# A graph attention and expert kernel: scores broadcast without diagonal tiles, weight remainders moved from GpSimd to VectorE, four one-hot rows moved to ScalarE, another order of the last outputs

### What is the reference?

```python
h = layernorm(x) @ W + b_w                          # 625 x 512
e = leaky_relu((h @ a[:512])[dst] + (h @ a[512:])[src] + b_a, 0.2)
w = exp(e)
alpha = w / segment_sum(w, dst)[dst]
x = x + segment_sum(alpha[:, None] * h[src], dst)

z = layernorm(x)
leaf = leaf_probs(z, rw, rb)                        # 3 levels of sigmoids, 625 x 8
h = gelu(einsum('nd,edh->neh', z, w1) + b1)         # 8 experts, 512 -> 2048
y = einsum('neh,ehd->ned', h, w2) + b2
return x + einsum('ned,ne->nd', y, leaf)
```

### Which lines change?

- The broadcast of the scores takes `s_dst` itself, read with a stride of zero, as the stationary operand and the identity as the moving one; the diagonal tiles on VectorE are gone.
- Steps 15 to 18 have two destination rows on ScalarE instead of one.
- The graph weights are loaded into another buffer, and the loads of the first expert weights stand ahead of the wait and the small vectors. Their six high parts are made in one run on ScalarE, their six remainders on VectorE ahead of the scores instead of on GpSimd between the reciprocal roots of the second normalization.
- Step 8 of the one-hot rows stands further back on VectorE, and two of the five maxima of the exponentials stand behind the weights of blocks 1 and 2.
- The last ten outputs run in another order, and the five stores of the last 5 rows of a block are issued by ScalarE.

```diff
 GROUPS = (7, 7, 6)
-ACT_ROWS = (1, 1, 2, 2, 2, 1, 1, 0, 0) + (1,) * 10 + (0,)
+ACT_ROWS = (1, 1, 2, 2, 2, 1, 1, 0, 0) + (1,) * 6 + (2,) * 4 + (0,)
 WARM_UP = 9
...
         with ExitStack() as gnn:
-            wg_raw = w1_raw[:].rearrange("p s k n -> p (s k n)").rearrange("p (k n) -> p k n", k=DK)
+            wg_raw = xt_raw[:, :, 0:D]
             count = sb(gnn, "count", [TB, NB, 2, OW])
...
             scratch = ex_sl[:, 0, 0:D]
-            diag = ex_sl[:, 1, 0:N].rearrange("p (b n) -> p b n", b=NB)
             ones_f = sb(gnn, "ones_f", [TB, TB])
...
         scores_ready = sem("scores_ready")
-        diag_ready = sem("diag_ready")
+        score_ready = sem("score_ready")
         sbc_done = sem("sbc_done")
...
+            load_w1(0, 0)
+            load_w1(0, 1)
+            load_w2(0, 0)
             sp.wait_ge(tp_done, NB)
...
             sp.dma_start(ba_bc[:], b_a.partition_broadcast(TB)).then_inc(vec_in, 16)
-            sp.wait_ge(wg_ready, DK)
-            load_w1(0, 0)
-            load_w1(0, 1)
-            load_w2(0, 0)
             load_w2(0, 1)
...
                 sp.dma_start(out[b * TB:b * TB + WIDE, :], acc[0:WIDE, b, :]).then_inc(out_written, 16)
-                sp.dma_start(out[b * TB + WIDE:(b + 1) * TB, :], acc[WIDE:TB, b, :]).then_inc(out_written, 16)
             sp.wait_ge(out_written, 32 * NB)
...
-            def weight_lo(*pieces):
-                for m in pieces:
-                    pool.wait_ge(front_hi_ready, m + 1)
-                    pool.tensor_tensor(FRONT_LO[m], FRONT_RAW[m], FRONT_HI[m].bitcast(F32),
-                                       ALU.subtract).then_inc(front_ready, 1)
-
...
                                        ALU.mult).then_inc(shift_ready, 1)
-                if b < 3:
-                    weight_lo(2 * b, 2 * b + 1)
...
             transposed_hi(3, 4)
-            far(9, 10)
+            far(9)
             for s in range(2):
...
             act.wait_ge(w2_in[0], 16)
+            weight_hi(0, 1, 2, 3, 4, 5)
+            far(10)
             for b in range(NB):
                 h_hi_part(b)
-                if 1 <= b <= 3:
-                    weight_hi(2 * b - 2, 2 * b - 1)
                 if b < NB - 1:
...
             tile_b(E - 1, QP - 1)
+            for b in range(NB):
+                act.wait_ge(y_added, NB * E + b + 1)
+                act.dma_start(out[b * TB + WIDE:(b + 1) * TB, :], acc[WIDE:TB, b, :]).then_inc(out_written, 16)
...
                                              scalar=0.0, op0=ALU.mult, op1=ALU.add,
-                                             accum_out=s[:, b:b + 1]).then_inc(dve_seq, 1)
-                    dve.wait_ge(dve_seq, landed())
+                                             accum_out=s[:, b:b + 1]).then_inc(score_ready, 1)
+                    dve.wait_ge(score_ready, 2 * b + half + 1)
...
             one_hot_step(7)
-            graph_weight_lo(0)
-            graph_weight_lo(1)
-            one_hot_step(8)
-            graph_weight_lo(2)
-            graph_weight_lo(3)
+            for k in range(DK):
+                graph_weight_lo(k)
             for b in range(3):
                 transposed_lo(b)
+            one_hot_step(8)
             for jb in range(NB):
...
             transposed_lo(4)
+            one_hot_step(9)
+            for m in range(FRONT_PIECES):
+                dve.wait_ge(front_hi_ready, m + 1)
+                dve.tensor_tensor(FRONT_LO[m], FRONT_RAW[m], FRONT_HI[m].bitcast(F32),
+                                  ALU.subtract).then_inc(front_ready, 1)
             dve.wait_ge(vec_in, 112)
-            one_hot_step(9)
             for b in range(NB):
...
                     graph_hidden_lo(b)
-            for b in range(NB):
-                dve.tensor_scalar(diag[:, b, :], ident[0:TB, 0:TB], s_dst[:, b:b + 1], None,
-                                  ALU.mult).then_inc(diag_ready, 1)
             dve.tensor_scalar(s_src_b[:], s_src[:], ba_bc[:, 0:1], None, ALU.add).then_inc(dve_seq, 1)
...
             exp_max(2)
-            exp_max(3)
+
...
             add_upper(2, 0)
-            exp_max(4)
             for jb in range(NB):
...
                 weights(jb)
+                if jb in (1, 2):
+                    exp_max(jb + 2)
             weights_lo(NB - 1)
...
             for b in range(NB):
-                pe.wait_ge(diag_ready, b + 1)
-                m = pe.matmul(r_ps[0:TB, 1 + b // 4, (b % 4) * TB:(b % 4 + 1) * TB], ones_f[:], diag[:, b, :],
-                              start=True, stop=True)
+                pe.wait_ge(score_ready, 2 * b + 1)
+                m = pe.matmul(r_ps[0:TB, 1 + b // 4, (b % 4) * TB:(b % 4 + 1) * TB],
+                              s_dst[:, b:b + 1].to_broadcast([TB, TB]), ident[0:TB, 0:TB], start=True, stop=True)
             m.then_inc(sbc_done, 1)
...
                     step(e, q)
-            for b in range(NB):
-                for t in range(2):
-                    output(E - 1, QP - 1, t, b)
+            for t, b in ((0, 0), (0, 1), (0, 2), (0, 3), (1, 0), (0, 4), (1, 1), (1, 2), (1, 3), (1, 4)):
+                output(E - 1, QP - 1, t, b)
```

### Where does the old version spend its time?

How to read it: one execution, slowest core, us unless ns; L and a number is a source line. 1 busy time by engine, 2 the same in 40 slices (tenths; PEclk the granted TensorE clock), 3 DMA queues, 4 the chain that set the end, 5 groups by cost and what they waited for, 6 DMA issues and landing times.

```text
span 966.3 us, 14969 instructions
## 1 busy us (share of the span) xinstructions
PE 949.1 (98%) x5293; PEld 847.3 (88%) x5293; DVE 702.9 (73%) x1325; ACT 494.6 (51%) x825; POOL 14.2 (1%) x30
## 2 busy tenths in 40 slices
PE   9898999999999999999999999999999999999997
PEld 8787798888888888888888888888888888888886
DVE  8798666778677776777777867777676777776764
ACT  7373364555554555554555455455545545555551
POOL 1000400000000000000000000000000000000000
PEclk9999999999999999999999999999999999999999
DMA  4400055222222222222222222222222222223201
GB/s 101 123 1 1 1 113 149 79 73 88 88 88 87 65 74 78 87 87 87 79 73 68 84 87 87 87 70 80 67 87 87 87 87 67 80 71 87 87 22 54
DMA packets 54782, 74.06 MB, mean 77 GB/s; under 512 B 3212, under 2 KB 36108, under 8 KB 54629
## 3 DMA queue, kind: packets, MB, share of 16 engines
q1 hardware_dynamic: 54754, 73.70, 25.7%
HBM read 72.41 MB, written 1.28 MB: 76 GB/s over the span
## 4 chain that ended last, share of the span: by engine, by line
PE 87%; DVE 7%; DMA 3%; POOL 1%; issue 1%; ACT 1%; SPq 0%; ACTq 0%; DVEq 0%
PE y_ps L1057 15%; PE y_ps L1058 15%; PE y_ps L1059 15%; PE r_ps L1057 13%; PE r_ps L1059 13%; PE r_ps L1058 13%; DMA w_raw<-in_w 2%; DVE oh_src L671 2%; DVE oh_dst L675 2%; PE y_ps L1071 1%; POOL wb_lo L364 1%; PE y_ps L1154 0%; DVE ex_sl L709 0%; PE y_ps L1155 0%; PE r_ps L1162 0%
## 5 line engine op out<-in xcount | busy, mean ns | idle before, releaser
L1057 PE MATMUL y_ps<-w_hi,h_hi 128*125 128x512 f32 x640 | 252.2, 394 | 1.6 <-DVE h_lo L914 1.6
L1058 PE MATMUL y_ps<-w_lo,h_hi 128*125 128x512 f32 x640 | 251.8, 393 | 0.0
L1059 PE MATMUL y_ps<-w_hi,h_lo 128*125 128x512 f32 x640 | 251.4, 393 | 0.0
L914 DVE TENSOR_TENSOR h_lo<-g,h_hi 128x314 fp32r<-128x314 f32 (+1 forms) x192 | 114.0, 594 | 143.6 <-ACT h_hi L526 143.6
L1059 PEld LDWEIGHTS y_ps<-w_hi,h_lo 128*125 128x125 f32 x640 | 118.5, 185 | 29.9
L1057 PEld LDWEIGHTS y_ps<-w_hi,h_hi 128*125 128x125 f32 x640 | 118.8, 186 | 11.5 <-DVE h_lo L914 2.1
L1058 PEld LDWEIGHTS y_ps<-w_lo,h_hi 128*125 128x125 f32 x640 | 118.5, 185 | 9.2
L1057 PE MATMUL r_ps<-s_hi,wt_hi 128*128 128x314 f32 x372 | 114.5, 308 | 1.1 <-DVE u L992 1.1
L1059 PE MATMUL r_ps<-s_hi,wt_lo 128*128 128x314 f32 x372 | 115.1, 309 | 0.0
L1058 PE MATMUL r_ps<-s_lo,wt_hi 128*128 128x314 f32 x372 | 114.0, 306 | 0.0
L526 ACT ACTIVATE h_hi<-g 128x314 fp32r<-128x314 f32 (+1 forms) x192 | 106.5, 555 | 7.0
(11 more groups left out here) (158 smaller groups left out, 1582.3 us busy)
## 6 DMA issues: line engine op xcount, KB each, us to landing
w_raw<-in_w SPq DMA_DIRECT2D x128, 512.0 KB, 3.6
b_all<-in_b SPq DMA_DIRECT2D x1, 1920.0 KB
acc<-in_x SPq DMA_DIRECT2D x1, 1200.0 KB
out_x<-acc SPq DMA_DIRECT2D x5, 240.0 KB
w_raw<-in_w_gnn SPq DMA_DIRECT2D x1, 1024.0 KB, 11.7
xn<-in_a_vec SPq DMA_DIRECT2D x2, 240.0 KB
xn<-in_b_w SPq DMA_DIRECT2D x1, 240.0 KB
b_all<-in_b SPq DMA_DIRECT2D x1, 80.0 KB
```

Source lines behind the costliest of these rows:

```text
L914: dve.tensor_tensor(h_lo[q % 2][:, tile, cols], g[:, tile, cols], h_hi[q % 2][:, tile, cols].bitcast(F32), ALU.subtract).then_inc(h_ready, 1)
L1057: pe.matmul(out_ap, lhs[0], rhs[0], start=start, stop=False, skip_group_check=onto)
L1058: pe.matmul(out_ap, lhs[0], rhs[1], start=False, stop=False, skip_group_check=onto)
L1059: return pe.matmul(out_ap, lhs[1], rhs[0], start=False, stop=stop, skip_group_check=onto)
```

### How fast was the old version?

| | |
|---|---|
| time, median of 3 runs | 967.78 us (966.73 to 968.4) |
| profiled execution, its own time | 968.12 us |
| its span | 966.3 us |
| TensorE / VectorE / ScalarE / GpSimd busy | 949.1 / 702.9 / 494.6 / 14.2 us |
| 30 to 60 us: VectorE / ScalarE busy | 24.34 / 12.75 us |
| 60 to 80 us: TensorE / VectorE / ScalarE busy | 16.78 / 19.89 / 14.90 us |
| 100 to 115 us: TensorE / VectorE / GpSimd busy | 14.43 / 11.73 / 10.26 us |
| 160 to 950 us: TensorE busy | 790.00 us |
| 950 to 967 us: TensorE busy | 10.71 us |

### What was predicted before the run?

TensorE was taken as never idle and untouched from 160 to 950 us, gains coming from VectorE and GpSimd waits in the graph stage and the last steps: 1.3 + 2.1 + 4 + 1.6 = 9 us, so 958.8 us, range 955.5 to 963.

### Faster or slower?

Faster: a run takes 0.84% less time than it did.

The changed kernel takes 959.12 us (median of 4 runs, 957.84 to 961.63), against 967.55 us of the kernel before (966.73 to 968.4): a ratio of 0.9916, 95% interval 0.9892 to 0.994, so 8.4 us less, between 6 and 10 us by the interval. The profiled execution took 957.84 us, its span is 956.0 us against 966.3 us, so the two traces differ by 10.3 us: the traced execution of the changed kernel is the fastest of its four, and that of the kernel before, 968.12 us, is 0.6 us above its median.

The account below looks back on a forecast made before the run.

Parts of the forecast that it names:

- Early stretch: Start of the graph stage: six weight remainders fill VectorE's wait for the broadcast vectors before the first bias; 1 to 2 us gained.
- Up to the last one-hot row: Graph stage up to 80.25 us: VectorE is full, so work taken off it shortens the time; 2.1 us after the first bias.
- One-hot rows: VectorE up to 80.25 us loses five diagonal tiles (1.06 us) and four destination rows (1.1 us): 2.1 us gained.
- ScalarE, forecast to end its rows at 77.5 us: Four more rows add 4.6 us to ScalarE's old end of 72.8 us, so it finishes just ahead of VectorE.
- Second normalization: GpSimd's three remainder pairs, 7.5 us ahead of reciprocal roots, go; other engines' work hides about half: 4 us gained.
- End: Last step: three more 0.7 us outputs ahead of TensorE's wait for the hidden remainder remove it: 1.6 us gained.
- the stores: Small stores of the last outputs on the second queue: 0.3 us gained at most.
- The strongest way to slower: ScalarE's rows end after VectorE's, TensorE starves, exponentials come 4.6 us late: about 970 us; any slower outcome given 0.04.
- the two early terms: Graph stage up to the last one-hot row: 1.3 us before the first bias plus 2.1 us on VectorE after it.
- GpSimd's term: Remainder pairs taken from between the second normalization's reciprocal roots: 4 us gained of 7.5 us.

### Why was the prediction right, and where a step was not?

The forecast was 958.8 us with a range of 955.5 to 963, and 959.12 us was measured. The main cause of the outcome is shown: waits taken out of the graph stage and of the last ten outputs, while the 790 us of the experts' steps in between are nearly as before. The two largest pieces are an earlier start of TensorE's first-layer products (with VectorE's step 8 of the one-hot rows alone put back ahead of the transposed remainders, the last one-hot row ended 2.9 us later) and a second normalization without weight remainders ahead of GpSimd's roots (with them alone put back, its stage took 2.7 us more). Taken back one at a time, the order of step 8, the place of the remainders, the four rows on ScalarE and the order of the last outputs made the changed kernel slower by 3.1, 1.9, 1.6 and 1.25 us in the medians. That is 7.9 of the 8.4 us, though such losses need not add up, and every one of these medians has an interval that overlaps that of the changed kernel. Point by point:

- **Early stretch, forecast 1 to 2 us (1.3 in the sum), because VectorE's first bias is late only for the broadcast vectors and the six remainders fill that wait.** The size at the first bias is right, 39.35 to 37.91 us, by another way. The change also puts step 9 of the one-hot rows, 2 us, ahead of that wait, and the vectors' loads are issued 2.5 us earlier (27.96 us instead of 30.48), behind TensorE's earlier transposes. So of the 5.05 us of waiting 0.61 us was left to fill: without the remainders on VectorE the first bias came at 35.02 us, and they cost 2.89 us there. Only with step 8 of the one-hot rows put back, when those loads were issued at 30.28 us again, did the remainders fill a wait, and the first bias came at 37.98 us.
- **Up to the last one-hot row: VectorE is full, so what is taken off it comes through. This is the step that failed.** The forecast for this point is 1.3 + 2.1 = 3.4 us, and 3.73 us were measured (80.52 to 76.79 us). But with step 8 of the one-hot rows put back ahead of the transposed remainders, and all that was taken off VectorE still off it, the first bias stayed at 37.98 us and the last row ended at 79.68 us, 0.84 us earlier than before the change. And with the six remainders put back on GpSimd, so that VectorE was 2.89 us ahead at the scores, TensorE still broadcast the scores at 58.28 us against 58.30, and the second normalization began 0.94 us earlier. What decides there is TensorE, which has the products of the first layer and the counts of six steps to do between 27 and 59 us without a gap. The changed order on VectorE hands it the transposed blocks so that it starts at 26.69 us instead of 28.86, with a wait of 0.42 us instead of 2.67 us ahead of it. Behind the long wait the granted clock fell, to 0.70 from 28 to 32 us; it did so in all three traces that have that wait (0.70 to 0.82) and in none of the five with the short one. Of the 3.5 us by which TensorE's broadcast came earlier, 2.17 us is the start and 1.34 us this clock. The forecast did not name that moved step at all, so the fit of its 3.4 us is luck.
- **One-hot rows, forecast 2.1 us, as VectorE is full and loses five diagonal tiles and four rows.** Right in size, given the earlier TensorE. (The forecast's 80.25 us is where the last piece of its chain starts; the row ends at 80.52.) Of the 3.73 us, 1.69 us was present at the last block's bias (58.74 to 57.05) and 2.04 us was gained behind it. The 1.69 us is the 1.44 of the first bias and 0.25 us by which VectorE's second block no longer waits: before, ScalarE's first copy of `h` stood behind a load of expert weights that landed at 43 us. That load was not moved alone. With one row on ScalarE instead of two, 1.06 us came back; the 1.06 us of the diagonal tiles was not tried alone.
- **ScalarE, forecast to end its rows at 77.5 us, just ahead of VectorE.** It ended at 73.8 us. It could begin with the copy of the scores at 59.59 us instead of 63.09; the forecast added 4.6 us to its old end and left that out.
- **Second normalization, forecast 4 us of GpSimd's 7.5 us.** The mechanism is shown, the term was mis-sized: 2.72 us. From VectorE's first sum of this normalization to TensorE's first product of the experts it took 14.97 us with the pairs put back between the roots, and 12.26 us with them on VectorE. What remains in the chain of waits there is TensorE's attention up to 106 us, which the forecast named as hiding part of the 7.5 us, and ScalarE's copies behind it; together they hide 4.8 us and not about half. Against it stands 0.94 us that the remainders cost on VectorE at the start of this stage; the forecast had them as mostly free.
- **End, forecast 1.6 us by the order and at most 0.3 us by the stores.** From the last step's last sum to the end of the span it is 13.5 us before the change and 11.9 us after it; with the old order alone put back it was 13.3 us. Of the stores no gain is to be seen: from VectorE's last addition to the end it is 3.1 us before the change, 3.4 us after it, and 2.9 us with the old order and the new stores; their place was not tried alone.
- **Not in the sum: the clock.** Besides the 1.34 us above, 1.65 us of the 10.3 us between the two traces is 40 products that ran at the lower clock before the change. Idle products that held the clock up at that place left the kernel before at 967.87 us against 967.32, so this is a difference of two executions and not shown as a gain of the change. The mean clock also goes with the spread of the runs: two of the four runs of the changed kernel had 0.999 and took 957.84 and 958.25 us, two had 0.997 and took 960.0 and 961.63 us, and the two traced executions had 0.999 (changed) and 0.994 (before). This fits traces that differ by 10.3 us and medians that differ by 8.4. Where the other executions lost it has no trace; in three variants of the changed kernel the clock fell between 100 and 108 us.

A further 0.64 us came in the experts, where VectorE's wait for a weight load ended after 9.57 us instead of 10.22; nothing was tried on that.

The strongest way to slower, TensorE starving on ScalarE's rows, did not come about, with three microseconds to spare.

The sum fits better than its parts. Where the forecast has 9.0 us, in the two early terms, the second normalization and the end, the traces have 3.73 + 2.72 + 1.56 = 8.0 us: GpSimd's term was 1.3 us too large, and the two early ones came out only by the step that the forecast did not name. The traces have 2.3 us more at the 40 products and in the experts, which the forecast does not mention, and the medians 8.4 us in all.

### What carries over to other kernels?

When one engine looks full, ask what it hands over and when: an order on VectorE that gave TensorE its input two microseconds earlier was worth 2.9 us at the last one-hot row, and six subtractions taken off VectorE, 3.7 us of work, 0.94 us. The chain of waits names one engine; a second one can be full right behind it. Small work for an idle engine is cheap only where nothing short and needed stands behind it in that engine's queue, and, for GpSimd, only where VectorE isn't in operations that it holds up. At the end of a kernel, put all outputs that need nothing new ahead of the first that waits.

### What did the hardware show that was not expected?

GpSimd's float32 subtractions hold up some of VectorE's operations for about as long as a whole subtraction. With the six subtractions on GpSimd from 30.28 to 38.93 us, five one-hot operations (16-bit, one tile in SBUF as input) that take 0.35 to 0.37 us took 1.30 to 1.41 us each, so about one of them for each subtraction; the one ahead of them, at 32.33 us, still took 0.37. The subtractions were slower too, the first four 1.53 us each (6.13 us together) and the last two 1.28 us, where a pair takes 2.53 us, 1.26 us each, in the variant that has them between the roots. The remainders of the transposed blocks at 31.15 us, with one input in PSUM, kept their 0.6 us beside the same GpSimd work. The Trainium skill, on its page "SBUF — State Buffer", section "Who interferes with whom", says that the two engines share a pair of ports under an exclusive lock, that whoever comes second waits for the whole instruction of the other, and that tensor_scalar in a two-port mode is one of the operations that take the pair while one with at most one SBUF input outside such a mode is not; the trace agrees as far as it shows: the one-hot operations, which are tensor_scalar, were held and the remainders with an input in PSUM were not, and each engine lost time to the other. In which mode an operation ran it does not show.

The same subtraction takes 1.26 us on GpSimd and 0.62 us on VectorE (2.48 us for four) in these traces. The Trainium skill, on its page "GPSIMD Engine Reference", section "4.1 Engine selection", puts two-input operations on GpSimd at about half VectorE's speed; the traces agree, with 1.26 against 0.62 us.

TensorE's clock also fell where the trace shows TensorE never idle. In three variants of the changed kernel (one row on ScalarE, the remainders early on GpSimd, step 8 put back) it went to its lower level behind 20 products of two columns each, which take 2.24 us as one group; TensorE was busy for all of the 4 us ahead of 100 us and of the 4 us behind it, and the granted clock was 1.00 in the first and 0.67 to 0.78 in the second. The timeline of the first of the three:

```profile
98.26 2.24 PE L1153 MATMUL r_ps<-ones_f,ex_lin 125*125 125x2 f32 x20
100.36 0.48 PE L1145 MATMUL y_ps<-hg_hi,attn_hi 125*125 125x512 f32 x1
...
102.01 0.63 PE L1145 MATMUL y_ps<-hg_hi,attn_hi 125*125 125x512 f32 x1
```

Products of 512 columns behind them take 0.63 us instead of 0.40. In the kernel before, the same happened at 104.68 us, but there GpSimd's pairs set the end of the stage. With GpSimd out of the way that stretch is on the path, and the stage, from the first sum of the second normalization to the experts' first product, took 13.8 us in all three variants instead of 12.26 (98.08 to 111.90, 98.01 to 111.81 and 99.62 to 113.43 us). In the traces of the changed kernel, of the one with the old order of the last outputs and of the one with the pairs between the roots the same 20 products were followed by no fall, and the first two took 12.26 us for the stage. So these products alone do not bring the fall about, and what else does stays open.
